# Resequencing the last steps of a token, attention and expert pipeline

**Profile.** One profiled execution on the slowest core, in us unless ns is written; L12 is line 12 of the kernel. 1 busy time (PEld: TensorE's weight loads), 2 busy tenths in 40 slices (PEclk: granted clock), 3 DMA queues, 4 the chain that ended last, 5 costly groups with the idle time before them and its releaser, 6 DMA issues.

```text
span 761.1 us, 21415 instructions
## 1 busy us (share of the span) xinstructions
PE 713.1 (94%) x6672; PEld 639.9 (84%) x6672; DVE 566.7 (74%) x1579; ACT 608.2 (80%) x2022; POOL 376.2 (49%) x390
## 2 busy tenths in 40 slices
PE   8589999999999999999999999988897788999996
PEld 8478888888898888889898888877776678999994
DVE  3166777888778887878778887888875468888875
ACT  4557898989898999989898999778676676899960
POOL 4652435666557566666557566545343464122200
PEclk9989999999999999999999999999999989999996
DMA  6432134242222122221221121120224012122205
GB/s 205 134 83 62 42 97 139 69 130 53 72 53 53 49 55 51 53 74 51 67 55 53 48 58 53 32 71 14 59 56 172 22 49 76 51 64 69 62 19 162
DMA packets 44274, 54.01 MB, mean 71 GB/s; under 512 B 13651, under 2 KB 31251, under 8 KB 43696
## 3 DMA queue, kind: packets, MB, share of 16 engines
q1 hardware_dynamic: 30048, 38.84, 17.9%
q0 software_dynamic: 12544, 12.87, 6.3%
q10 hardware_dynamic: 1616, 1.48, 0.6%
HBM read 42.69 MB, written 10.26 MB: 70 GB/s over the span
## 4 chain that ended last, share of the span: by engine, by line
PE 43%; DVE 25%; ACT 19%; issue 7%; DMA 3%; POOL 2%; DVEq 0%; ACTq 0%; SPq 0%; POOLq 0%
ACT prob L826 12%; DVE qkv L1000 5%; PE psTP L452 5%; DVE qkv L1003 5%; PE psTP L454 4%; PE psTP L453 4%; PE psTP L723 4%; PE psSO L723 4%; DVE prob L1116 4%; PE psTP L524 3%; PE psSO L543 3%; DMA x_raw<-in_x 3%; PE psSO L668 3%; ACT qkv L803 3%; PE psSO L576 2%
## 5 line engine op out<-in xcount | busy, mean ns | idle before, releaser
L1349 POOL DMA_INDIRECT expert_rows<-hn,slot x128 | 167.7, 1310 | 63.0 <-issue 31.9
L826 ACT ACTIVATE prob<-psSO,rmin 93x93 f32<-93x93 f32 x512 | 151.9, 355 | 8.2 <-DVE rmin L1086 8.0
L1282 POOL TENSOR_TENSOR x_lo<-x_raw,x_hi 128x752 fp32r<-128x752 f32 x64 | 115.3, 1802 | 51.9 <-ACT x_hi L795 51.4
L1000 DVE SCALAR_TENSOR_TENSOR qkv<-psTP,taps,qkv 128x368 f32<-128x368 f32 x192 | 112.6, 586 | 20.9 <-ACT qkv L803 20.4
L803 ACT ACTIVATE qkv<-psTP,taps 128x372 f32<-128x372 f32 x192 | 113.1, 589 | 11.4 <-PE psTP L454 10.7
L1003 DVE SCALAR_TENSOR_TENSOR qkv<-psTP,taps,qkv 128x364 f32<-128x364 f32 x192 | 114.5, 597 | 6.8
L452 PE MATMUL psTP<-x_hi,wtok_hi 128*128 128x376 f32 x256 | 97.5, 381 | 2.8 <-POOL x_lo L1282 2.8
L826 ACT ACTIVATION_READ_ACCUMULATOR prob<-psSO,rmin 93x1 f32 x512 | 98.7, 193 | 0.0
L454 PE MATMUL psTP<-x_hi,wtok_lo 128*128 128x376 f32 x256 | 86.3, 337 | 0.0
L453 PE MATMUL psTP<-x_lo,wtok_hi 128*128 128x376 f32 x256 | 86.2, 337 | 0.0
L452 PE MATMUL psTP<-xnT_hi,wqkv_hi 128*128 128x372 f32 x192 | 77.6, 404 | 7.7 <-DVE qkv L1003 6.6
(11 more groups left out here) (198 smaller groups left out, 1711.9 us busy)
## 6 DMA issues: line engine op xcount, KB each, us to landing
x_raw<-in_x SPq DMA_DIRECT2D x64, 376.0 KB
w1s<-in_w POOLq DMA_DIRECT2D x8, 512.0 KB
w<-in_w SPq DMA_DIRECT2D x4, 1024.0 KB
out<-resid SPq DMA_DIRECT2D x16, 160.0 KB, 2.5
xsE<-expert_rows SPq DMA_DIRECT2D x36, 64.0 KB, 1.9
xs<-expert_rows SPq DMA_DIRECT2D x36, 64.0 KB, 1.8
xs<-expert_rows POOLq DMA_DIRECT2D x36, 64.0 KB, 2.1
expert_rows<-hn,slot POOLq DMA_INDIRECT x128
```

The source lines that it names most:

```text
L826: i = nc.scalar.activation(prob[:, a, hh, :], psS[:NT, a, hh * NT:(hh + 1) * NT], ACT.Exp, bias=rmin[:, a, hh:hh + 1], scale=-1.0, accum_o ...
L1000: nc.vector.scalar_tensor_tensor(dst[:, :, 1:NT], src[:, :, 0:NT - 1], taps[:, k, 1:2], dst[:, :, 1:NT], ALU.mult, ALU.add).then_inc(tap1_ ...
L1282: nc.gpsimd.tensor_tensor(x_lo[u][:, 0:PIECE], x_raw[u][:, :], x_hi[u][:, 0:PIECE].bitcast(F32), ALU.subtract)\
L1349: nc.gpsimd.indirect_dma_start(rows, bass.IndirectOffsetOnAxis(slot[1 - u][:, c:c + 1], 0), hn[1 - u][:, c % GB, :], None)\
```

**Timings so far.**

| what | value |
|---|---|
| time, median of 3 (lowest, highest) | 760.93 us (758.69, 762.31) |
| the profiled execution's own time | 763.01 us |
| its span | 761.1 us |
| TensorE (PE) busy | 713.1 us, 94% |
| ScalarE (ACT) busy | 608.2 us, 80% |
| VectorE (DVE) busy | 566.7 us, 74% |
| GpSimd (POOL) busy | 376.2 us, 49% |
| PE busy between 558 and 648 us | 76.00 of 90 us |
| PE busy between 660 and 680 us | 20.00 of 20 us |

**Reference program.**

```python
h = tokens(x)                                   # (64, 93, 128): patches of 16 samples, stride 8, times W, plus b
h = h + attention(layernorm(h, gamma, beta))    # 8 heads of 64, causal, ALiBi, a 3-tap depthwise filter on q, k, v
y = layernorm(h)
top_vals, top_idx = top_k(y @ gate_weight.T, 2) # 16 experts
routing_w = softmax(top_vals)
mask = any(top_idx == expert)
hid = silu(einsum('td,efd->tef', y, w1))        # F = 512
h_mean = einsum('tef,te->ef', hid, mask) / maximum(counts, 1)
y_mean = einsum('ef,edf->ed', h_mean, w2)       # one row of 128 for each expert
h = h + einsum('tk,tkd->td', routing_w, y_mean[top_idx])
```

**Change tried.**

- In steps 17 and 18 the sums of the exponentials and their reciprocals go to another bank of PSUM (`sums`), and the scores of these steps, but for the first slot of step 17, wait no longer for the scaled probabilities of the row before.
- In slots 1 to 3 of step 18 the evacuation of attention's output (`attn_copy`) moves behind the exponentials, and its product with w_out, and the residual addition, move to the following slot, into columns of another bank (`psLate`).
- In five late slots VectorE and not ScalarE copies the second half of the transposed probabilities.
- All `zero_products` (products of zeros whose result nobody reads) of steps 17 to 19 go; those at the very start and behind the tiles stay.
- The quads of expert tiles are cut into parts and set between the pieces of step 19: quads 0 to 2 and half of quad 3 now stand in steps 19 and 20, where quads 0 and 1 stood. VectorE's sums of their tiles move likewise, and partly between the instructions that work out the table of tiles. The table's transpose is behind quad 4 and no longer behind quad 2.
- VectorE copies its first expert weights in slot 1 of step 18 (before: slot 3) and ScalarE its own in slot 0 of step 19 (before: slot 3 of step 18). VectorE clears `mean` ahead of the last quad instead of in step 19. In step 18 the gate's top-two search (`route`) moves from slot 2 to slot 3.
- In step 19 the weight exp(-gap) is formed on GpSimd as a power of 1/e (`einv`) and not on ScalarE, and the scatter of the group before starts with two transfers instead of five, with the statistics' four operations ahead of the next three.

The core of the diff:

```diff
         psWout = psO[:NT, 0, 384:512]
+        psLate = psP[1][:NT, 384:512]
...
-        den, rden = psS[:NT, :, 4 * NT:4 * NT + 4], psS[:NT, :, 4 * NT + 4:4 * NT + 8]
+
+        def sums(t):
+
+            if not isinstance(t, int) or t <= NG:
+                return psS[:NT, :, 4 * NT:4 * NT + 4], psS[:NT, :, 4 * NT + 4:4 * NT + 8]
+            bank = psTok if t == NG + 1 else psP[0]
+            return tuple(bank[:NT, at:at + 8].rearrange("p (a h) -> p a h", a=2) for at in (496, 504))
 
...
+        def late_slot(t, s):
+
+            return at(t, s, (2, 0), (2, 1), (2, 2), (2, 3), (3, 0))
+
+        LAST_QUADS = range(4, EARLY // QUAD)
+        TABLE_QUAD = 4
 
...
                 wait(pe, exp_done, n * 2)
-                wait(pe, prob_ready, n)
+                if not isinstance(t, int) or t <= NG or at(t, s, (1, 0)):
+                    wait(pe, prob_ready, n)
...
                 pe.wait_ge(prob_ready, n)
-                wait(pe, res_add, n - 1)
+                if at(t, s, (2, 2), (2, 3), (3, 0)):
+                    pe.wait_ge(a_evac, n - 1)
+                else:
+                    wait(pe, res_add, n - 1)
...
+            def out_product(n, dst):
+
+                pe.wait_ge(a_evac, n)
+                if dst is psLate:
+                    pe.wait_ge(res_add, n - 1)
+                for j in range(QB):
+                    mm = nc.tensor.matmul(dst, attnT[:, j, :], wout[:, j, :],
+                                          start=(j == 0), stop=(j == QB - 1))
+                mm.then_inc(out_mm, 1)
...
-                    if isinstance(t, int) and NG < t <= NG + 3 and (t < NG + 3 or s == 0):
-                        pe.wait_ge(early_table, 1)
-                        zero_products(psTok, 4)
-                    if isinstance(t, int) and t == NG + 3 and s == 2:
-                        pe.wait_ge(xs_evac, QUAD)
-                        zero_products(psTok, 12)
+                    if at(t, s, (3, 0)):
+                        turn_quad(0)
+                        out_product(n - 1, psLate)
+                    if at(t, s, (3, 1)):
+                        up_quad(1, 0, 2)
+                        turn_quad(2)
+                        up_quad(1, 2, 2)
...
                     if f.tok:
                         tok_taps(t, s, 0, 1)
+                    if at(t, s, (2, 2), (2, 3)):
+                        out_product(n - 1, psLate)
+                    if at(t, s, (3, 0)):
+                        up_quad(0, 0, 1)
                     if prev:
                         weigh(s, n)
-                    if q is not None and s == 0:
-                        turn_quad(q)
+                    if at(t, s, (3, 0)):
+                        up_quad(0, 1, 1)
+                    if at(t, s, (3, 3)):
+                        up_quad(2, 1, 1)
+                        turn_quad(3)
+                        up_quad(2, 2, 1)
...
-                            up_quad(q - 1, 2, 2)
-                            turn_quad(q)
+                        if at(t, s, (3, 3)):
+                            up_quad(2, 3, 1)
...
-                        for j in range(QB):
-                            mm = nc.tensor.matmul(psWout, attnT[:, j, :], wout[:, j, :],
-                                                  start=(j == 0), stop=(j == QB - 1))
-                        mm.then_inc(out_mm, 1)
-                    if q is not None and s == 0:
-                        up_quad(q, 0, QUAD)
+                    if prev and not at(t, s, (2, 1), (2, 2), (2, 3)):
+                        out_product(n, psWout)
+                    if at(t, s, (3, 0)):
+                        turn_quad(1)
+                        up_quad(0, 2, 2)
+                    if at(t, s, (4, 0)):
+                        up_quad(3, 0, 2)
...
-            up_quad(2, 0, QUAD)
-            pe.wait_ge(tcol_ready, 1)
-            pe.wait_ge(rwT_evac, NG)
-            for c in range(2):
-                mm = nc.tensor.matmul(psV[0:1, c * 128:(c + 1) * 128], tcol[:, c:c + 1], ident[:, :],
-                                      start=True, stop=True)
-            mm.then_inc(table_mm, 1)
...
+            turn_quad(4)
+            up_quad(3, 2, 2)
             for q in LAST_QUADS:
-                if q == LAST_QUADS[0]:
-                    turn_quad(q)
...
+                if q == TABLE_QUAD:
+                    pe.wait_ge(tcol_ready, 1)
+                    pe.wait_ge(rwT_evac, NG)
+                    for c in range(2):
+                        mm = nc.tensor.matmul(psV[0:1, c * 128:(c + 1) * 128], tcol[:, c:c + 1], ident[:, :],
+                                              start=True, stop=True)
+                    mm.then_inc(table_mm, 1)
...
-                        for a in range(2):
+                        for a in range(1 if late_slot(t, s) else 2):
...
+                    if at(t, s, (3, 0)):
+                        for k in range(NX):
+                            if copies_early(k):
+                                expert(ac, lambda d, w: nc.scalar.activation(d, w, ACT.Copy), k, k, w_act_ready)
+                    if prev and not at(t, s, (2, 1), (2, 2), (2, 3)):
+                        attn_copy(n)
...
-                    if f.gate and s == 3:
+                    if f.gate and s == 3 and not at(t, s, (3, 3)):
...
+                    if at(t, s, (3, 0)):
+                        residual(n - 1, psLate)
+                    if late_slot(t, s):
+
+                        dve.wait_ge(p_tr, n * 2)
+                        dve.wait_ge(pv_mm, n - 1)
+                        nc.vector.tensor_copy(probT[:, 1, :, :].rearrange("p h n -> p (h n)"), psPT[1]).then_inc(p_evac, 1)
+                    if at(t, s, (2, 2), (2, 3)):
+                        residual(n - 1, psLate)
+                    if at(t, s, (2, 3)):
+                        route(t - 4)
...
-                        if not f.attn:
-                            sum_quad(0)
+                    if at(t, s, (3, 1)):
+                        sum_quad(0)
+                    if at(t, s, (3, 2)):
+                        sum_quad(1)
                     if f.gate and s == 3:
...
+                    if prev and f.proj and not f.tok and not f.norm:
+                        residual(n, psWout)
...
+            sum_quad(2, 1, 3)
...
+            sum_quad(3)
...
-            sum_quad(1)
+            sum_quad(TABLE_QUAD)
...
                         scatter(t - 5, u, 2 * s, 2)
                     if f.scat and f.gate and not f.attn and s == 1:
+                        scatter(t - 5, u, 2, 3)
+                    if at(t, s, (3, 3)):
+
+                        pool.wait_ge(gap_done, NG)
+                        nc.gpsimd.tensor_tensor(egap[:, :], einv[:, :], gap[:, :], ALU.pow).then_inc(egap_done, 1)
```

More of the change, by code:

```diff
@@ L56 @@
 ESTRIDE = 32
+EINV = 0.36787944117144233
 C_IOTA, C_BASE, C_TILE, C_BLK, C_REP, C_END = 0, E, 2 * E, 2 * E + 1, 2 * E + 1 + GB, 2 * E + 1 + GB + 128
@@ L87, in build @@
         half = sb("half", [NT, GB])
+        einv = sb("einv", [NT, GB])
         zeros = sb("zeros", [128, D])
@@ L216, in build @@
             sem("wtok_hi_done"), sem("wtok_lo_done"), sem("wqkv_hi_done"), sem("wqkv_lo_done"), sem("pads_ready"))
-        half_ready = sem("half_ready")
+        half_ready, einv_ready = sem("half_ready"), sem("einv_ready")
         consts_ready, zeros_ready, taps_ready, bias_cast, rwzero_ready = (
@@ L372, in expert, with at @@
             copy(wtile[k % NX][:, :], w1s[:, bass.ds(at, F)]).then_inc(done, 1)
-        def quad(t, s):
-            return {(NG + 3, 0): 0, (NG + 3, 2): 1, (NG + 3, 3): 2}.get((t, s)) if isinstance(t, int) else None
-        LAST_QUADS = range(3, EARLY // QUAD)
+        def at(t, s, *slots):
+            return isinstance(t, int) and (t - NG, s) in slots
+        def late_slot(t, s):
+            return at(t, s, (2, 0), (2, 1), (2, 2), (2, 3), (3, 0))
+        LAST_QUADS = range(4, EARLY // QUAD)
+        TABLE_QUAD = 4
         def copies_early(i):
@@ L522, in up_quad @@
                         pe.wait_ge(conv_done, NG * NBLK)
+                        pe.wait_ge(res_add, B - 1)
                     for j in range(FB):
@@ L629, in step @@
                         mm.then_inc(hnT_tr, 1)
-                    if q is not None and s == 2:
-                        turn_quad(q)
+                    if at(t, s, (3, 2)):
+                        up_quad(2, 0, 1)
                     if f.tok:
                         tok_taps(t, s, 0, 1)
+                    if at(t, s, (2, 2), (2, 3)):
+                        out_product(n - 1, psLate)
+                    if at(t, s, (3, 0)):
+                        up_quad(0, 0, 1)
                     if prev:
                         weigh(s, n)
-                    if q is not None and s == 0:
-                        turn_quad(q)
+                    if at(t, s, (3, 0)):
[4 more added lines that the diff above has]
+                        up_quad(2, 2, 1)
                     if f.proj:
@@ L657, in step @@
```

(89 more changed lines are left out.)

6 lines of the change are left out of this document (removed).

**Outcome.**

| | before | after |
|---|---|---|
| time, median of four runs | 760.71 us | 747.25 us |
| lowest, highest | 758.69, 762.31 us | 746.37, 749.49 us |
| span of the profiled run | 761.1 us | 744.7 us |
| PE, ACT, DVE busy | 713.1, 608.2, 566.7 us | 697.8, 601.7, 569.1 us |

What follows compares the result with a forecast made beforehand. The prediction took TensorE as the bound behind 640 us and summed 5 us (attention-only step), 1 us (step before) and 7 us (interleaved quads) to 13 us less: 748 us, 8 times in 10 between 741 and 757.

Steps and rivals of the forecast that it cites:

- The bound behind 640 us: Behind 640 us TensorE is the bound, busy all of 660 to 680 us; expert tiles done earlier come off the end.
- What can be removed at most: From 558 to 648 us, TensorE's idle time, zero products and half-clock products: about 28 us removable at the very most.
- The loop of a slot in step 18: Attention-only step: scores no longer wait for reciprocal and scaling, 1.3 us off each of four slots, 5 us.
- Step 17: The step before the attention-only one, where the filter keeps VectorE busy as well: 1 us saved in all.
- Step 19: Layer norm, gate and routing: interleaved quads fill 7 us of 13 us of zeros, idle time and slow-clock products.
- the longer VectorE queue: Sums of tiles between the links of the table, with later weight copies, keep the rest of the 13 us unfilled.
- The strongest way to the other side: Attention slots and first quads: without zeros TensorE falls to half clock, costing 25 us against 13 saved, near 773 us.

**Why the prediction was right.**

The forecast was 748 us as a sum of 13 us: 5 us from step 18 (attention only), 1 us from step 17 (attention and projection), 7 us from step 19 on. Measured were 747.25 us and 13.5 us. The gain has two main causes. With step 19 and the weight copies ahead of it changed, and the attention of steps 17 and 18 as before, the kernel took 753.86 us, 7.0 us less than before: parts of quads now stand where TensorE waited, ran zeros or ran at half clock. The changes to steps 17 and 18 brought the other 6.6 us, and 5.1 us of them are the wait of the scores for the scaled probabilities and the zeros that filled it, gone together: with both put back the changed kernel took 752.33 us.

That the sum came so near is in part luck. Between the two traces the three terms measured 4.27, 4.33 and 6.84 us instead of 5, 1 and 7 us; the 3.3 us that were missing in one were made up by smaller losses in the others, by 0.84 us more behind the quads, and by the 1.1 us between the stages' sum (14.6 us) and the medians' difference.

- The bound behind 640 us, TensorE: right. From the first tile behind the quads to the end the two traces take 101.13 and 101.97 us, so what was won ahead of it came off the end.
- What can be removed at most, taken at about 28 us: a slip, twice. The forecast's own terms (14 us idle, seven sets of zeros of 1.1 us, one of 2.87 us, 5 us of slow clock) come to 29.6 us, and between 558 and 648 us there are six such sets, not seven. The change removes nine: it acts from 540 us on, and that stretch leaves out two slots of step 17.
- The loop of a slot in step 18, taken at 5 us: near in size (4.27 us, 29.82 to 25.55 us), and right only in part in its reason, 1.3 us a slot from the wait for the scaling. Wait and zeros together are 1.20 us of the step (26.75 us with both put back, at full clock). The late output products with VectorE's copies are 1.73 us, and the earlier weight copies with the later gate search 1.34 us. With only the wait put back the changed kernel took 755.16 us, 7.9 us more, with TensorE idle 0.49 to 1.78 us ahead of the scores in six slots; part of that is the clock, for with zeros in the idle time as well it took 752.33 us.
- Step 17, taken at 1 us: the term that was mis-sized. It measured 4.33 us (33.55 to 29.22 us). The forecast had VectorE busy there and took its filter to be the bound. It was not: VectorE is busy for 26 us of the step in both kernels. TensorE idled only 0.5 us ahead of the scores before, but its zeros of 1.06 us hid the wait for the scaling, which in one slot ended 0.13 us ahead of them (556.87 and 557.00 us). With both gone the four slots give 0.7 to 1.4 us each; with both put back the step takes 32.67 us, 3.45 us of the 4.33. Zeros put back alone make it 31.34 us.
- Step 19, taken at 7 us: right in size, 6.84 us between the traces and 7.06 us in the trace of the run with attention as before. It was forecast as idle, zero and slow-clock time filled by quads. Idle time hardly moved (6.40 to 5.50 us); the zeros (2.87 us) and the clock (mean 0.91 to 0.97, an estimate of 3.5 us) gave it. This rests on the traces: no run parts the two, nor the quads' new order from the scatter's new order and the weight on GpSimd. One long wait was made anew, as the forecast's last sentence on the longer VectorE queue had it, shown below: the product waits 2.99 us for a weight copy that stands behind the table's instructions on VectorE.
- The strongest way to the other side, half clock without zeros: its mechanism is real, its condition failed. In the changed kernel the clock is 1.00 from 540 to 620 us, because the wait went with the zeros. Without the zeros and with the wait it falls: the kernel before took 763.35 us with its zeros alone removed (2.5 us more, clock 0.60 to 0.89 between 560 and 590 us), and the changed kernel with the wait took 755.16 us against 752.33 us with the zeros as well. The price was 2.5 to 2.8 us, not the 25 us forecast: the clock came back each time, at the latest after some 10 us (0.50 from 578 to 587 us, 1.00 from 588 us on, in the kernel before without zeros).

The wait in the quads of the changed kernel, by PE's timeline:

```profile
615.96 2.05 PE L539 MATMUL psTP<-xsQ,qkv 128*128 128x128 f32 x16 [0.17 <-DVE qkv L381]
621.01 1.16 PE L539 MATMUL psTP<-xsQ,qkv 128*128 128x128 f32 x8 [2.99 <-DVE qkv L381]
622.39 2.08 PE L539 MATMUL psTP<-xsQ,qkv 128*128 128x128 f32 x8 [0.23 <-DVE qkv L381]
```

Eight products take 1.16 us, and behind the wait 2.08 us: this is the half clock that is left. Before, sixteen took 3.76 us in this stage and 1.95 us later.

The Trainium skill, page "PSUM — Partial Sum Buffer", section "PSUM bank collisions raise a hardware error", has two engines kept apart by bank and quadrant, not by address. By that rule the scores could not drop their wait while VectorE read the sums out of the scores' own banks; the change moves the sums to another bank for it. No run here shows a collision.

**What to carry to other kernels.**

Products of zeros that fill a wait cost little (0.5 us of a step of 33.5 us here) and hold the clock as long as the wait is there; once it is gone they are in part on the path. So take both out together, and do not judge by either alone: here removing the zeros alone made the kernel before 2.5 us slower, putting them back alone made the changed kernel 3.5 us slower by the medians (2.4 us by the ratios, with overlapping intervals), and putting back both, wait and zeros, 5.1 us. And when a timeline shows an engine busy with filler right up to its next real work, look for what that work would have waited for: no idle time is shown there, yet there is a wait to remove. That is what the forecast missed in step 17.

**What the runs showed of the hardware.**

- Idle pieces of 1.2 to 1.5 us ahead of the scores of each slot were enough to lose the full clock: with the wait put back alone PE idles 1.23, 1.53 and 1.25 us ahead of the scores of three slots, and the mean clock is 0.84 from 560 to 570 us and 0.81 from 570 to 580 us. With zeros in the same waits it is 1.00 in both. Half clock is 1.2 of 2.4 GHz, and the sixteen scores then take 1.57 instead of 0.90 us (kernel before without zeros). In the Trainium skill, the page "TensorE: Matmul & The Clock Gate", section "HAM oscillation — how this bites in real kernels", tells of a clock lost again and again by waits for transfers between groups of products. The rows agree that waits do it, and here the waits of a slot, none over 1.53 us, were enough.
- The clock does not follow from one gap alone. The changed kernel and the one with the output products back in their slots run the same work up to the first slot of step 18 and both idle 1.53 us there, at 570.7 us. In the trace of the first the clock stays at 1.00; in that of the second it is 0.50 from 573 to 575 us.
